# A Mamba block and a feed-forward block on one core: the feed-forward is computed inside the scan, and sums move to GpSimd

## The edit

- `ffn_phase` is gone. Its weights are loaded during `combine_phase`, rounded at the start of the scan, and its steps become entries of `SSM_STEPS`: "turn" and "turned" (the transposed activations), eight "h" and "relu" (up projection and its activation), eight "y" (down projection), "F" and "LN2" (residual sum and layer norm), "last" (scaling). Some of them run one segment behind the scan, some two ("late"). The matmuls are in float32 instead of three bfloat16 parts. The result stays in `x2`, now two buffers, and is stored straight to the output.
- PSUM: the decay ring shrinks from 4 banks to 2, `y_ps` from 2 to 1; `g_ps` (1) and `fy_ps` (2) are new. The drive has no ring of its own any more: GpSimd writes it into the ring `h`, and the scan runs in place.
- The convolution leaves VectorE: ScalarE makes the products ("tap"), GpSimd adds them up ("conv"). The sums of softplus leave VectorE: ScalarE does `abs`, `relu` and `u - 1` ("back"), GpSimd the rest ("lost", "part", "delta").
- The order of nearly all steps and of the loads is new, and the Newton step of the layer norm takes one VectorE instruction fewer.

```diff
-DRING = 4
+DRING = 2
 SSM_STEPS = {
-    "PE": [(3, "O", 0), (7, "O", 1), (11, "X", 0), (11, "direct", 0), (13, "X", 1), (15, "X", 2), (17, "X", 3), (21, "Z", 0),
...
+    "PE": [(1, "X", 0), (1, "y", 2), (2, "h", 4), (4, "X", 1), (4, "y", 3), (7, "X", 2), (8, "X", 3), (10, "h", 5),
+           (10, "O", 0), (12, "O", 1), (14, "direct", 0), (15, "y", 4), (16, "P", 0), (16, "h", 6), (16, "y", 5), (17, "h", 7),
+           (19, "T", 0), (20, "T", 1), (21, "T", 2), (23, "direct", 1), (26, "T", 3), (26, "y", 6), (30, "Z", 0), (31, "y", 7),
+           (33, "Z", 1), (36, "Z", 2), (37, "direct", 2), (40, "turn", 0), (43, "Z", 3), (46, "h", 0), (50, "h", 1),
+           (50, "y", 0), (53, "h", 2), (55, "direct", 3), (59, "y", 1), (60, "h", 3)],
+    "ACT": [(0, "relu", 3), (5, "X", 0), (5, "tap", 0), (8, "X", 1), (9, "tap", 1), (11, "X", 2), (11, "relu", 4),
+            (12, "tap", 2), (12, "X", 3), (15, "tap", 3), (16, "gate", 0), (20, "silu", 0), (21, "relu", 5), (22, "P", 0),
+            (23, "relu", 6), (24, "relu", 7), (24, "T", 0), (26, "T", 1), (26, "T", 2), (28, "T", 3), (30, "exp", 0),
+            (32, "one", 0), (34, "back", 0), (36, "Z", 0), (37, "apply", 0), (38, "ln", 0), (40, "Z", 1), (42, "Z", 2),
+            (45, "turned", 0), (50, "relu", 0), (52, "last", 0), (55, "relu", 1), (58, "Z", 3), (62, "relu", 2)],
+    "DVE": [(4, "skip", 3), (15, "O", 0), (19, "O", 1), (19, "LN", 0), (21, "skip", 0), (22, "halo", 0), (23, "P", 0),
+            (23, "LN", 1), (34, "F", 0), (37, "skip", 1), (38, "F", 1), (38, "LN2", 0), (43, "LN2", 1), (53, "skip", 2)],
+    "Pool": [(8, "conv", 0), (13, "conv", 1), (15, "conv", 2), (19, "conv", 3), (25, "root", 0), (38, "lost", 0),
+             (38, "part", 0), (38, "lost", 1), (41, "lost", 2), (41, "part", 1), (42, "delta", 0), (44, "root2", 0),
+             (45, "part", 2), (46, "lost", 3), (47, "part", 3), (51, "delta", 1), (54, "delta", 2), (54, "delta", 3),
+             (57, "u", 0), (58, "u", 1), (59, "u", 2), (63, "u", 3)],
 }
...
 # ScalarE
-                        act.wait_ge(scan_done, n * UNITS + k + 1 + RING - DRING)
+                        act.wait_ge(scan_done, n * UNITS + k + 1)
                         act.activation(decay[:, k % DRING], delta_s[:, c % 2, j], ACT.Exp, scale=a_neg[:, k:k + 1]
                                        ).then_inc(decay_done, 1)
...
+                        elif kind == "tap":
+                            act.wait_ge(x_copied, (n * CH + c) * 2 + 2)
+                            if c == 0 and not first:
+                                act.wait_ge(soft_done, n * CH)
+                            for tap in range(DC - 1):
+                                i = c * (DC - 1) + tap
+                                if i >= CH:
+                                    act.wait_ge(conv_done, n * CH * (DC - 1) + i + 1 - CH)
+                                act.activation(pre[:, i % CH], xb[:, c, tap:tap + SEG], ACT.Copy,
+                                               scale=conv_w[:, c, tap:tap + 1]).then_inc(tap_done, 1)
...
+                            act.activation(hid[:, c % 2], g_ps[:], ACT.Relu, bias=f_b1[:, c:c + 1]).then_inc(relu_done, 1)
...
 # VectorE
-                        dve.tensor_tensor_scan(h[:, k % RING], decay[:, k % DRING], drive[:, k % RING],
+                        dve.tensor_tensor_scan(h[:, k % RING], decay[:, k % DRING], h[:, k % RING],
...
-                                dve.scalar_tensor_tensor(xc[v][:, c], xb[:, c, tap:tap + SEG], conv_w[:, c, tap:tap + 1],
-                                                         xc[v][:, c], ALU.mult, ALU.add).then_inc(conv_done, 1)
...
-                                dve.scalar_tensor_tensor(du[:], du[:], 1.0, ex[:], ALU.subtract, ALU.subtract
-                                                         ).then_inc(soft_done, 1)
...
-                                dve.scalar_tensor_tensor(pre[:], pre[:], 0.0, du[:], ALU.max, ALU.subtract
-                                                         ).then_inc(soft_done, 1)
...
-                                dve.tensor_tensor(delta[:], delta[:], pre[:], ALU.add).then_inc(soft_done, 1)
...
 # GpSimd
-                        pool.wait_ge(scan_done, n * UNITS + k + 1)
-                        pool.tensor_tensor(drive[:, k % RING], du_s[:, c % 2, j], b_sb[:, v, g], ALU.mult
-                                           ).then_inc(drive_done, 1)
+                        if j == 0 and not (isinstance(n, int) and n == 0 and q < 2):
+                            pool.wait_ge(hc_done, n * QUADN + q - 1)
+                            pool.wait_ge(carry_done, n * QUADN + q - 1)
+                        pool.tensor_tensor(h[:, k % RING], du_s[:, c % 2, j], b_sb[:, g], ALU.mult).then_inc(drive_done, 1)
...
+                        if kind == "conv":
+                            for tap in range(DC - 1):
+                                pool.wait_ge(tap_done, (n * CH + c) * (DC - 1) + tap + 1)
+                                if tap:
+                                    pool.wait_ge(conv_done, (n * CH + c) * (DC - 1) + tap)
+                                pool.tensor_tensor(xc[v][:, c], xc[v][:, c], pre[:, (c * (DC - 1) + tap) % CH], ALU.add).then_inc(conv_done, 1)
+                        elif kind == "lost":
+                            pool.tensor_tensor(ex[:, c], delta[:, c], ex[:, c], ALU.subtract).then_inc(lost_done, 1)
+                        elif kind == "part":
+                            pool.tensor_tensor(pre[:, c], pre[:, c], ex[:, c], ALU.subtract).then_inc(part_sum, 1)
+                        elif kind == "delta":
+                            pool.tensor_tensor(delta[:, c], du[:, c], pre[:, c], ALU.add).then_inc(soft_done, 1)
...
 # TensorE
+                    def late(self, x, n, v):
+                        if kind == "h":
+                            for k in range(KD):
+                                mm = pe.matmul(g_ps[:], f_w1[:, k, c * P:(c + 1) * P], x3T[:, k], start=(k == 0), stop=(k == KD - 1))
+                        elif kind == "y":
+                            pe.wait_ge(relu_done, n * FK + c + 1)
+                            for a in range(TPS):
+                                mm = pe.matmul(fy_ps[:, a // 2, (a % 2) * D:(a % 2 + 1) * D], hid[:, c % 2, a * P:(a + 1) * P],
+                                               f_w2[:, c], start=False, stop=(c == FK - 1 and a % 2 == 1))
...
             combine_phase(nc, x1_rows, done_rows, pos_sb, ident_f, x2_rows, x2T_rows, later + more)
             mamba_phase(nc, x2_rows, x2T_rows, b_rows, delta_rows, du_rows, weights, ssm_in, ffn, ffn_in, ident_f, out_rows)
-        ffn_phase(nc, x3_rows, fw1, fw2, fb1, fb2, ident_f, out_rows)
```

More of the change, by code:

```diff
@@ L1140 @@
 RING = 8
-DRING = 4
+DRING = 2
 BCROWS = 2 * DS
 SSM_STEPS = {
[5 rows of a table removed]
[L1154 to L1159, removed]
-}
-SSM_BEHIND = ("O", "LN", "root", "apply")
-SSM_OWN = ("direct",)
[5 rows of a table added]
+    "ACT": [(0, "relu", 3), (5, "X", 0), (5, "tap", 0), (8, "X", 1), (9, "tap", 1), (11, "X", 2), (11, "relu", 4),
[9 more added lines that the diff above has]
+             (57, "u", 0), (58, "u", 1), (59, "u", 2), (63, "u", 3)],
+}
+SSM_BEHIND = ("O", "LN", "root", "apply", "turn", "turned")
+SSM_LATE = ("F", "LN2", "root2", "last")
+SSM_OWN = ("direct", "gate")
+FK_BEHIND = {"h": 4, "relu": 3, "y": 2}
 SSM_WEIGHTS = 12
@@ L1235, in mamba_phase @@
+        fy_ps = s.ps("fy_ps", [P, 2, SEG])
+        f_w1, f_w2, f_b1, f_b2 = (fw[n] for n in ("w1", "w2", "b1", "b2"))
         ready, direct_added, shift_done = (s.sem(n) for n in ("ready", "direct_added", "shift"))
-        xT_in, x2_in, stored = s.sem("xT_in"), s.sem("x2_in"), s.sem("stored")
+        xT_in, stored = s.sem("xT_in"), s.sem("stored")
+        x2_in = [s.sem("x2_in0"), s.sem("x2_in1")]
+        part_done, total_done, quant = s.sem("part"), s.sem("total"), s.sem("quant")
+        turn_done, turned, up_done, relu_done, down_done, last_sum, last_shift = (s.sem(n) for n in (
+            "turn", "turned", "up", "relu", "down", "last_sum", "last_shift"))
@@ L1256, in bodies @@
             body.start()
[L1257 to L1261, removed]
+            segment(body, engine, 0, 0, 0, True)
+            segment(body, engine, 1, 1, 1, True)
+            with loop(1, NSEG // 2 - 1) as r:
+                segment(body, engine, r * 2, 0, 2, True)
+                segment(body, engine, r * 2 + 1, 1, 2, True)
+            segment(body, engine, NSEG - 2, 0, 2, True)
+            segment(body, engine, NSEG - 1, 1, 2, False)
             for _, *x in SSM_STEPS[engine]:
-                if place(x) == "behind":
+                if place(x) == "late":
+                    body.late(x, NSEG - 2, 0)
+                elif place(x) == "behind":
                     body.behind(x, NSEG - 1, 1)
+            for _, *x in SSM_STEPS[engine]:
+                if place(x) == "late":
+                    body.late(x, NSEG - 1, 1)
         def place(x):
```

(109 more changed lines are left out.)

554 lines of the change are left out of this document (198 added, 356 removed), and 4 rows, old and new, of the table SSM_STEPS.

## What the kernel has to compute

```python
# Mamba block, x: [2, 2048, 256], 512 channels, 16 states
xz = x @ W_in
x_b, z = jnp.split(xz, 2, axis=-1)
xpad = jnp.pad(x_b, ((0, 0), (D_CONV - 1, 0), (0, 0)))
xc = conv_b
for k in range(D_CONV):                                   # depthwise convolution, 4 taps
    xc = xc + xpad[:, k:k + Tlen, :] * conv_w[:, k]
xc = _silu(xc)
proj = xc @ W_xproj
delta = jax.nn.softplus(delta_raw @ W_dt + b_dt)
A_bar = jnp.exp(delta[..., None] * A)
Bx = delta[..., None] * B_in[:, :, None, :] * xc[..., None]
def step(h, ins):
    a_t, bx_t, c_t, xc_t = ins
    h = a_t * h + bx_t
    y_t = jnp.einsum('bds,bs->bd', h, c_t) + D_param * xc_t
    return (h, y_t)
y = jnp.swapaxes(ys, 0, 1) * _silu(z)
x = _layernorm(x + y @ W_out)

# feed-forward block, weights rounded to -1, 0, 1
Wq1, Wq2 = _quantize(W1), _quantize(W2)                   # clip(round(W / (mean|W| + EPS)), -1, 1)
h = jax.nn.relu(jnp.einsum('bsd,fd->bsf', x, Wq1) + b1)   # 256 -> 1024
x = _layernorm(x + jnp.einsum('bsf,df->bsd', h, Wq2) + b2)
```

## Where the time went without the edit

| | |
|---|---|
| time, median of 3 runs | 3256.2 us (3253.03 to 3256.75) |
| the profiled execution's own time, its span | 3249.39 us, 3247.7 us |
| granted TensorE clock over the span | 0.805 |
| busy over the span: PE, DVE, ACT, POOL | 2223.6, 2193.1, 1472.2, 988.1 us |
| busy from 1750 to 3248 us, scans (first segment, and the 7 others) | 74.5, 547.9 us |
| busy from 1750 to 3248 us, weighing by C | 289.5 us |

### Profiler output for the unedited kernel

How to read it: one execution, slowest core, us unless ns; L and a number is a source line. 1 busy time by engine, 2 the same in 40 slices (tenths; PEclk the granted TensorE clock), 3 DMA queues, 4 the chain that set the end, 5 groups by cost and what they waited for, 6 DMA issues and landing times. The chain is left out here.

```text
span 3247.7 us, 38078 instructions
## 1 busy us (share of the span) xinstructions
PE 2223.6 (68%) x10778; PEld 958.9 (30%) x10779; DVE 2193.1 (68%) x2503; ACT 1472.2 (45%) x2562; POOL 988.1 (30%) x837
## 2 busy tenths in 40 slices
PE   7479998999998582799944356464655546443787
PEld 4123332333332172466631012111111112011455
DVE  1677776877772052122243799999898989996786
ACT  3026666667667510122214354555546364532443
POOL 3000100000010003000030565656565655662554
PEclk9569999999999885899966667676766667556899
DMA  6930221123000296101152433433333433431011
GB/s 183 159 150 8 41 38 28 19 38 38 8 15 12 72 245 209 49 29 32 32 189 82 104 98 66 123 66 98 72 95 80 104 94 70 102 78 60 20 39 33
DMA packets 178905, 249.77 MB, mean 77 GB/s; under 512 B 38314, under 2 KB 105482, under 8 KB 177818
## 3 DMA queue, kind: packets, MB, share of 16 engines
q1 hardware_dynamic: 169874, 219.72, 28.8%
q10 hardware_dynamic: 5792, 19.70, 1.5%
q0 software_dynamic: 3072, 8.39, 0.8%
HBM read 175.67 MB, written 72.09 MB: 76 GB/s over the span
## 5 line engine op out<-in xcount | busy, mean ns | idle before, releaser
L452 DVE TENSOR_REDUCE att_mx<-att_mx_ps 128x1 f32<-128x1024 f32 (+5 forms) x704 | 661.9, 978 | 227.5 <-PE att_mx_ps L315 147.5
L399 ACT ACTIVATE att_prob<-att_st_ps 128x512 f32<-128x512 f32 (+3 forms) x1280 | 600.5, 536 | 401.6 <-PE att_st_ps L345 391.4
L1675 POOL TENSOR_TENSOR ssm_drive<-ssm_du_s,ssm_b_sb 128x512 f32<-128x512 f32 x512 | 652.7, 1302 | 366.9 <-DVE ssm_h L1576 350.4
L1576 DVE TENSOR_TENSOR_SCAN ssm_h<-ssm_decay,ssm_carry,ssm_drive 128x512 f32<-128x512 f32 x448 | 547.9, 1266 | 46.0 <-ACT ssm_decay L1491 43.5
L1491 ACT ACTIVATE ssm_decay<-ssm_delta_s,ssm_a_neg 128x512 f32<-128x512 f32 x512 | 346.1, 687 | 333.3 <-DVE ssm_h L1576 315.8
L328 PE MATMUL att_mx_ps<-att_ka,att_qa 96*128 96x512 bf16 (+3 forms) x1280 | 384.4, 377 | 85.7 <-DVE att_mx L452 49.2
L1401 PE MATMUL ssm_c_ps<-ssm_bc,ssmw_sel 96*128 96x512 bf16 x128 | 68.3, 534 | 517.9 <-DVE ssm_hc L1586 517.9
L345 PE MATMUL att_st_ps<-att_qa,att_ka 99*128 99x512 bf16 (+3 forms) x1280 | 380.6, 353 | 33.5 <-ACT att_prob L399 19.7
L426 POOL TENSOR_SCALAR_AFFINE_SELECT att_prob<-att_prob 128x512 f32<-128x512 f32 x128 | 81.3, 635 | 942.3 <-ACT att_prob L399 942.3
L358 PE MATMUL att_acc_ps<-att_prob,att_va 128*32 128x512 f32 (+3 forms) x2560 | 302.5, 544 | 4.9 <-POOL att_prob L426 4.9
L1586 DVE TENSOR_TENSOR ssm_hc<-ssm_h,ssm_c_ps 128x2048 f32<-128x2048 f32 x128 | 289.5, 2262 | 1.2 <-DVE ssm_h L1576 1.1
(11 more groups left out here) (207 smaller groups left out, 2733.8 us busy)
## 6 DMA issues: line engine op xcount, KB each, us to landing
ssm_delta_s<-delta_rows SPq DMA_DIRECT2D x128, 256.0 KB, 4.6
ssm_du_s<-du_rows SPq DMA_DIRECT2D x128, 256.0 KB, 7.2
att_qa<-qk_parts SPq DMA_DIRECT2D x48, 256.0 KB, 9.9
moe_w<-in_ew ACTq DMA_DIRECT2D x1, 8192.0 KB, 23.1
ctx_rows<-att_num SPq DMA_DIRECT2D x32, 256.0 KB, 2.0
wo_num<-ctx_rows SPq DMA_DIRECT2D x8, 1024.0 KB, 7.1
wo_inv<-inv_rows SPq DMA_DIRECT2D x32, 256.0 KB, 9.6
moe_w<-in_ew SPq DMA_DIRECT2D x1, 8192.0 KB, 41.9
```

Source lines behind the costliest of these rows:

```text
L399: act.activation(prob[:, e % PRING, c0:SEG], st_ps[:, e % 3, c0:SEG], ACT.Exp, scale=HD ** -0.5).then_inc(exp_done, 1)
L452: dve.tensor_reduce(mx[:, heads[0]:heads[-1] + 1, i, int(t0 > 0)], src, AX.X, ALU.max).then_inc(mx_read, 1)
L1576: dve.tensor_tensor_scan(h[:, k % RING], decay[:, k % DRING], drive[:, k % RING], 0.0 if first else carry[:, k:k + 1], ALU.mult, ALU.add). ...
L1675: pool.tensor_tensor(drive[:, k % RING], du_s[:, c % 2, j], b_sb[:, v, g], ALU.mult).then_inc(drive_done, 1)
```

## Forecast, written ahead of the run

VectorE sets the scan's time, with four engines near their limits after the change. 3256 - 259 (phase) - 32 (scan) + 65 (end) + 15 (start) gives about 3045 us, 8 times in 10 between 2965 and 3125.

## On the chip

Faster: a run takes 7.8% less time than it did.

The changed kernel takes 3004.71 us, median of four runs (2996.31 to 3008.61), against 3256.47 us (3253.03 to 3264.97) before: a ratio of 0.922, 95% interval 0.9193 to 0.9247. The profiled executions have spans of 3000.8 and 3247.7 us, so the traces hold 246.9 us of the difference.

The account below looks back on a forecast made before the run.

Parts of the forecast that it names:

- The end: After the last scan: removing the feed-forward phase saves about 259 us; last projections, layer norms and store add about 65 us.
- The scan: Inside the scan: 140 to 150 us per segment, likeliest 145; 4 us less than before, 32 us over eight.
- The convolution and softplus steps taken off it: VectorE, per segment: twelve convolution steps of 910 ns and three softplus passes of about 2.3 us go, some 18 us.
- The feed-forward's sums and second layer norm: VectorE in the scan: the folded feed-forward adds these, about 4 us per segment.
- The time left for VectorE's waits: In the scan: a segment likeliest takes 145 us, against some 124 us of VectorE work.
- the 124: VectorE's work per scan segment, some 124 us; the segment would not run that fast, with four engines near their limits.
- the 121 forecast: GpSimd per segment: 24 more passes, 31 us, and a second root take it from 88 to about 121 us.
- TensorE: In the scan: about 32 instructions of 512 columns and 64 of 256 add some 45 us per segment at today's clock.
- The halved decay ring: In the scan: any ScalarE work longer than two scans, 2.5 us, now stops VectorE.
- The start: Ahead of the first scan: rounding and a longer chain cost another 15 us.
- The rival: Lockstep scan, two decay banks: 175 us a segment, about 3285 us in all; slower by over 0.2% given 0.03.

## Afterwards

### Why the prediction came out as it did

The main cause of the gain of 252 us is that the feed-forward no longer stands alone behind the scan. With the fold alone, convolution and softplus sums left on VectorE, the kernel took 3049.9 us, 209 us less than the kernel before that was timed beside it (3258.9); what follows the last weighing shrank from 285.5 to 75.4 us, and the scan grew by only 11.4 us. With only the sums moved off VectorE, and the feed-forward a phase of its own behind the scan, the kernel took 3191.5 us, 67 us less than before. Where the fold is there, moving the sums is worth 45 us (3049.9 to 3004.7). Both of these kernels keep the new order of steps, the drives written into the ring `h` and the ring of two decays, which were not tried apart.

The prediction was 3045 us, between 2965 and 3125; 3004.7 was measured. The direction was right, and so was where the gain comes from, the phase behind the scan and a shorter scan; the gain was forecast 40 us too small. In the traces the end was off by 17 us, the scan by 14 and the start by 4, all to the same side; the rest lies between the traces and the medians. Inside the scan two errors offset each other, the price of TensorE's new work was too high, and the smaller decay ring did not hold up VectorE more than before.

1. **The end.** The prediction took off 259 us for the phase and put back 65 for the last projections, layer norms and store. The end after the last weighing took 74.1 us, where the kernel before had spent 26.6 between its last weighing and the first wait of the feed-forward (2988.82 - 2962.23): 47.5 us came back, not 65. No row stood behind the 65, so which part of it was too large stays open. TensorE is busy for 57 of the 74 us at a clock of 0.94, against 0.79 in the scan of the same kernel, and an up-projection instruction takes 597 ns there and 705 in the scan. Of the end's chain the page gives 33.63 us as "issue"; TensorE's timeline shows what fills it. The first fence is the chain (start us, us, what), the second the timeline (start us, us, engine and line, operation, count, idle before and what released it), both of the changed kernel:

```profile
2957.35 1.01 POOL ssm_lnf_rough L1018
2958.35 33.63 issue
2991.98 1.05 POOLq L1339
```
```profile
2957.41 1.98 PE L1569 MATMUL ssm_g_ps<-ssm_x3T,ffnw_w 128*128 128x512 f32 x4 [1.11 <-ACT ssm_x3T L1683]
2960.24 1.98 PE L1569 MATMUL ssm_g_ps<-ssm_x3T,ffnw_w 128*128 128x512 f32 x4 [0.84 <-ACT ssm_hid L1696]
...
2964.06 1.99 PE L1578 MATMUL ssm_fy_ps<-ffnw_w,ssm_hid 128*128 128x256 f32 x8
...
2984.82 3.62 PE L1578 MATMUL ssm_fy_ps<-ffnw_w,ssm_hid 128*128 128x256 f32 x16
```

   Up and down projections of the last segment alternate from 2957.41 to 2988.44 us: work, and no wait.

2. **The scan.** The prediction gave 140 to 150 us per segment, likeliest 145, and 32 us less over eight. In mid-scan a segment went from 148.7 to 141.9 us, 6.8 less where 4 were forecast, and the whole stretch fell by 46.4. VectorE's work was forecast at some 124 us a segment and came to 127.8 (511.37 / 4): it fell by 10.3 us, not 14. The convolution and softplus steps taken off it were sized well, 17.6 us a segment for some 18. The feed-forward's sums and second layer norm were too low, 6.8 us for about 4, as three instructions of that layer norm on 128 x 4 elements take 1.0 to 1.2 us each beside a busy GpSimd (last section). The time left for VectorE's waits was put too high: 21 us a segment (145 - 124), where it came to 14.0. That the segment came out near its forecast is thus in part luck. That it would not run at the 124 held, and GpSimd was one of the reasons named, at 115 us a segment for the 121 forecast: freed of its convolution and softplus sums VectorE waited 52.5 us for GpSimd in the stretch, against 5.9 with the sums still on VectorE.

3. **TensorE.** The prediction added some 45 us a segment for the feed-forward's matmuls, at the clock of before. In the four middle segments they took about 38 us each (153.4 us, the sum of their groups), and the old matmuls took 10 us less than before (330.8 to 292.1 us over four), so that TensorE's busy time grew by 25 us a segment (320.7 to 422.4 us over four). The granted clock rose from 0.69 to 0.83 there, a mean of the two levels 1.2 and 2.4 GHz, and matmuls became shorter: those that add up the states went from 923 to 778 ns between 1830 and 2900 us. The Trainium skill, "TensorE: Matmul & The Clock Gate", section "What's actually happening", says that the default state is throttled and activity releases it. The rows agree with the direction: over the whole stretch, 606 us busy at 0.67 and 773 us at 0.79. A cost taken from a throttled stretch overstated here work that filled its gaps.

4. **The halved decay ring.** The prediction expected ScalarE work longer than two scans to stop VectorE. VectorE does wait for decays in the changed kernel, 40.2 us with two banks, but the kernel before waited no less with four:

```profile
DVE ssm_h L1576 <- ACT ssm_decay L1491: 46.5, 26, 4.0
```

   With two banks, the feed-forward folded in and the sums still on VectorE, it waited only 13.7 us. Without the fold, a ring of four cut the waits for decays from 61.2 to 43.4 us, but waits for GpSimd rose by as much, as the copy of the last state had to come two units later and GpSimd's waits for it grew from 30.6 to 129.0 us; the kernel became 22 us slower, and its trace shows 17 us more in short instructions of VectorE that took longer. What the ring costs by itself, and what keeps the waits for decays from growing, stays open.

5. **The start.** Forecast +15 us, measured +10.9. In the traces the first scan begins at 1811.7 us before and at 1822.6 after; with the fold alone it begins at 1813.5 and with only the sums moved at 1812.0. In the changed kernel GpSimd's four passes for the drive factor ahead of the first scan take 8.86 us, under VectorE's rounding of the weights, against 4.92 in the kernel before. The rest is not told apart: without the fold, and so without the rounding, the kernel with four decay banks began its first scan at 1819.5.

The rival, a scan in lockstep at 175 us a segment, did not come about: a segment took 141.9 us, and VectorE is busy in 90% of the changed scan stretch. Some of what it still waits for is the order of a queue. With the first load of B at a border of two segments issued ahead of the queue's wait for the stored drive factor, the kernel took 2989.0 us, 15.7 us less than the changed kernel.

### What to carry to other kernels

A phase that stands alone behind a loop bound by one engine is worth folding into the loop when its work falls on the other engines: here 211 us of the end were bought with 11 to 14 us of the scan. TensorE's higher clock (0.65 to 0.79 where the fold was added to the moved sums) may have paid part of it, which was not tried. Work moved off the busiest engine onto its supplier is not gained in full: of 129 us taken from VectorE, 71 came back as waits, most of them for GpSimd (52.5 us in place of 5.9). After such a move, look at what feeds the supplier, including the order of the DMA queue's waits, before taking the new waits for its work.

### What was not expected of the hardware

Instructions on 128 x 4 elements in the feed-forward's layer norm take 0.16 us or 1.19 us. In the changed kernel, all executions of two of them (columns: line, engine, operation, out<-in, count; duration ns min/median/max; first and last start; form):

```profile
L1012 DVE SCALAR_TENSOR_TENSOR ssm_lnf_rstd<-ssm_lnf_nr,ssm_lnf_rough x8: 161/1188/1193, 2187.7 to 2993.6; 128x4 f32<-128x4 f32 x8
L1776 DVE SCALAR_TENSOR_TENSOR ssm_lnf_shift<-ssm_lnf_mv,ssm_lnf_rstd x8: 161/1184/1185, 2188.9 to 2993.8; 128x4 f32<-128x4 f32 x8
```

The last two of each, at the end where GpSimd stands still, are short; in the loop all but one take about seven times as long, near the 1270 ns of one GpSimd pass. One layer norm in the loop shows why: VectorE's instructions and GpSimd's passes at that time (start us, us, engine and line, operation, count).

```profile
2472.03 1.01 DVE L1010 SCALAR_TENSOR_TENSOR ssm_lnf_nr<-ssm_lnf_nr,ssm_lnf_rough 128x4 f32<-128x4 f32 x1
2473.07 1.19 DVE L1012 SCALAR_TENSOR_TENSOR ssm_lnf_rstd<-ssm_lnf_nr,ssm_lnf_rough 128x4 f32<-128x4 f32 x1
2474.30 1.18 DVE L1776 SCALAR_TENSOR_TENSOR ssm_lnf_shift<-ssm_lnf_mv,ssm_lnf_rstd 128x4 f32<-128x4 f32 x1
```
```profile
2471.93 1.09 POOL L1852 TENSOR_TENSOR ssm_pre<-ssm_pre,ssm_xb 128x512 f32<-128x512 f32 x1
2472.98 1.27 POOL L1837 TENSOR_TENSOR ssm_h<-ssm_du_s,ssm_b_sb 128x512 f32<-128x512 f32 x1
2474.20 1.26 POOL L1849 TENSOR_TENSOR ssm_xb<-ssm_delta,ssm_xb 128x512 f32<-128x512 f32 x1
```

The three end at 2473.04, 2474.26 and 2475.48 us, each within 0.02 us of the end of a GpSimd pass (2473.02, 2474.25 and 2475.46). The one short instruction in the loop, an `ssm_lnf_shift` at 2889.12 us, starts just after GpSimd's passes end (2885.35 + 3.72 = 2889.07) and takes 0.16 us. The Trainium skill, "SBUF — State Buffer", section "Who interferes with whom", says that a VectorE instruction with two inputs in SBUF contends with a GpSimd instruction that reads SBUF, and calls the port pair that the two share an exclusive lock. The trace agrees. It agrees for longer instructions too: with convolution and softplus sums on VectorE, whose steps read two SBUF operands, a GpSimd drive took 1367 ns in place of 1270 (1302 in the kernel before). The scan, with its decay in PSUM and its drive in SBUF, kept its 1266 to 1268 ns while GpSimd's busy share of the stretch rose from 60 to 80%.
